# Four of eight plane evacuations moved from VectorE to ScalarE in a spectral stage

**Profile.** One profiled execution on the slowest core, in us unless ns is written; L12 is line 12 of the kernel. 1 busy time (PEld: TensorE's weight loads), 2 busy tenths in 40 slices (PEclk: granted clock), 3 DMA queues, 4 the chain that ended last, 5 costly groups with the idle time before them and its releaser, 6 DMA issues.

```text
span 6090.9 us, 80275 instructions
## 1 busy us (share of the span) xinstructions
PE 5425.3 (89%) x27160; PEld 3996.2 (66%) x27160; DVE 3585.3 (59%) x6883; ACT 1854.0 (30%) x2880; POOL 782.2 (13%) x613
## 2 busy tenths in 40 slices
PE   7798897988979889798898988989899898998988
PEld 4584865848658486575856758567585674856747
DVE  7554575546755467464674655646556475564754
ACT  2321413224142241422314223242332423314232
POOL 0200302003020030200202002030120301203011
PEclk9899998999989999899998999999999999999989
DMA  8358093681936819267192762927629186291852
GB/s 201 100 149 225 22 268 85 162 212 26 266 83 169 205 32 264 79 184 190 48 257 70 203 171 69 247 59 212 162 75 246 54 217 157 81 245 49 222 151 83
DMA packets 1382049, 913.38 MB, mean 150 GB/s; under 512 B 31640, under 2 KB 1276904, under 8 KB 1375336
## 3 DMA queue, kind: packets, MB, share of 16 engines
q1 hardware_dynamic: 1381608, 907.70, 57.4%
HBM read 454.59 MB, written 452.98 MB: 149 GB/s over the span
## 4 chain that ended last, share of the span: by engine, by line
issue 86%; POOL 10%; PE 2%; POOLq 0%; DVE 0%; ACT 0%; DVEq 0%; ACTq 0%
POOL area L901 2%; POOL area L897 2%; POOL area L905 2%; POOL area L915 2%; POOL area L909 1%; POOL area L947 1%; PE ps L740 1%; PE ps L680 0%; PE ps L681 0%; PE ps L696 0%; PE ps L697 0%; PE ps L627 0%; PE ps L728 0%; PE ps L646 0%; POOLq L900 0%
## 5 line engine op out<-in xcount | busy, mean ns | idle before, releaser
L897 POOL TENSOR_TENSOR area<-area 128x512 f32<-128x512 f32 (+1 forms) x96 | 128.1, 1334 | 4422.9 <-ACT area L805 4422.9
L740 PE MATMUL ps<-blk_o,area 98*128 98x128 f32 x6144 | 692.4, 275 | 0.0
L740 PEld LDWEIGHTS ps<-blk_o,area 98*128 98x128 f32 x6144 | 688.6, 192 | 0.0
L498 PE MATMUL ps<-image,band 128*128 128x384 f32 x1536 | 629.1, 491 | 0.0
L500 PE MATMUL ps<-image,band 128*128 128x381 f32 x1536 | 616.8, 483 | 0.0
L499 PE MATMUL ps<-image,band 128*128 128x381 f32 x1536 | 616.8, 483 | 0.0
L1151 DVE COPY area<-ps 128x512 f32<-128x512 f32 x128 | 125.4, 1017 | 807.2 <-PE ps L596 807.2
L1106 DVE SCALAR_TENSOR_TENSOR image<-ps,rstd,image 128x768 f32<-128x768 f32 x384 | 387.9, 1010 | 323.6 <-PE ps L500 323.6
L1109 DVE BATCH_NORM_STATS2 yparts<-image 128x6 f32<-128x384 f32 x1024 | 522.4, 552 | 17.5
L1285 DVE TENSOR_TENSOR image<-image,ps 128x1024 f32<-128x1024 f32 x384 | 469.1, 1222 | 105.4 <-PE ps L740 82.6
L499 PEld LDWEIGHTS ps<-image,band 128*128 128x128 f32 x1536 | 292.1, 190 | 203.2
(11 more groups left out here) (186 smaller groups left out, 9002.8 us busy)
## 6 DMA issues: line engine op xcount, KB each, us to landing
y_px<-image SPq DMA_DIRECT2D x512, 384.0 KB, 5.1
out<-image SPq DMA_DIRECT2D x256, 768.0 KB, 7.5
image<-x SPq DMA_DIRECT2D x192, 768.0 KB, 9.3
area<-y_px SPq DMA_DIRECT2D x96, 1024.0 KB, 12.5
area<-y_px SPq DMA_DIRECT2D x128, 512.0 KB, 9.0
area<-x SPq DMA_DIRECT2D x64, 768.0 KB, 8.4
x_px<-area SPq DMA_DIRECT2D x224, 192.0 KB, 3.1
area<-x_px SPq DMA_DIRECT2D x256, 128.0 KB, 2.5
```

Of the source, the lines that this page charges most:

```text
L498: mm(o, band[:, 1, :], x, start=True, stop=False)
L740: last = mm(o[:, :, :, i], turned[0:T, (2 * v + bank) * (w // 2) + i, :], blk_o[0:T, c:c + m, :], start=i == 0, stop=True, skip_group_chec ...
```

**Old kernel.**

| | before |
|---|---|
| time, median of 3 runs (lowest to highest) | 6096.11 us (6075.84 to 6098.14) |
| time of the profiled execution, and its span | 6093.12 us, 6090.9 us |
| busy TensorE (PE) | 5425.3 us, 89% |
| busy VectorE (DVE) | 3585.3 us, 59% |
| busy ScalarE (ACT) | 1854.0 us, 30% |
| busy GpSimd (POOL) | 782.2 us, 13% |
| `plane_2_out` on VectorE, line 1151 | 125.4 us, 128 copies of 1017 ns |
| reciprocals on VectorE, line 1159 | 323.5 us, 96 of 3370 ns |

**Computes.**

```python
x = x + L0_conv(_gn(x), ...)          # 3x3, one weight for all channels
x = x + L1_conv(_gn(x), ...)

def L1_conv(x, ...):
    x1 = _c1x1(x, conv1_w)                                   # 192 -> 48 channels
    x_0, x_05, x_1 = (x1[:, :C0], x1[:, C0:C1 - C0], x1[:, C1 - C0:C1])
    Fre = _frft2d(x_05.astype(C64), angle)                   # fractional planes
    mag, pha = (jnp.abs(Fre), jnp.angle(Fre))
    mag_out = _c1x1(_c3x3(mag * mask1, ...) * mask1 + _c1x1(mag * mask2, ...) * mask2, ...)
    pha_out = _c1x1(pha, pha_w, pha_b)
    ifrft = jnp.abs(_frft2d(lax.complex(mag_out * cos(pha_out), mag_out * sin(pha_out)), -angle))
    fre = jnp.fft.rfft2(x_1)                                 # Fourier planes
    ...
    return _c1x1(jnp.concatenate([x_0o, ifrft, x_1o], axis=1), conv2_w)
```

**Patch.** The evacuations of fractional units 4 to 7 move from VectorE's program, where they stood in pairs between `inverse(0)`, `inverse(1)`, `signs(0)` and `inverse(2)`, to ScalarE's loop over units. There `plane_2_out(u - 2)` now follows `plane_1_out(u)` from u = 6 on, and not only from u = 10 on; for u = 6 and u = 8 that is ahead of `squares(1)` and `squares(2)` of the same step. The bytes copied and their layout stay the same. A new semaphore counts ScalarE's four, and TensorE's wait for a free PSUM bank and `squares` wait on the one or the other.

```diff
@@ TensorE, plane_2(u) @@
                         if u - 4 < PAIRS:
-                            pe.wait_ge(S["plane_2_out_r"], n * PAIRS + u - 3)
+                            if u - 4 < 4:
+                                pe.wait_ge(S["plane_2_out_r"], n * 4 + u - 3)
+                            else:
+                                pe.wait_ge(S["plane_2_out_a"], n * 4 + u - 7)
@@ ScalarE @@
                 def plane_2_out(u):
                     p = u - PAIRS
                     act.wait_ge(S["plane_2"], pa + u + 1)
+                    if p < 0:
+                        nc.scalar.copy(re_im(0)[:, :, 2 * u:2 * u + 2, :],
+                                       ps[:, 2 + u % 4, :].rearrange("p (c r w) -> p r c w", c=2, r=2))\
+                            .then_inc(S["plane_2_out_a"], 1)
+                        return
                     nc.scalar.copy(re_im(1)[:, :, 2 * p:2 * p + 2, :],
...
                 def squares(j):
                     k, a, b = LOTS[j]
-                    act.wait_ge(S["plane_2_out_f" if k else "plane_2_out_r"], n * PAIRS + b // 2)
+                    if k:
+                        act.wait_ge(S["plane_2_out_f"], n * PAIRS + b // 2)
+                    elif b <= 8:
+                        act.wait_ge(S["plane_2_out_r"], n * 4 + b // 2)
+                    else:
+                        act.wait_ge(S["plane_2_out_a"], n * 4 + b // 2 - 4)
...
                 for u in range(2 * PAIRS):
                     plane_1_out(u)
-                    if u >= PAIRS + 2:
+                    if u >= 6:
                         plane_2_out(u - 2)
                     if u in (4, 6, 8):
                         squares((u - 4) // 2)
@@ VectorE @@
                 for u in range(4):
                     plane_2_out(u)
                 inverse(0)
-                plane_2_out(4)
-                plane_2_out(5)
                 inverse(1)
                 signs(0)
-                plane_2_out(6)
-                plane_2_out(7)
                 inverse(2)
                 signs(1)
                 inverse(3)
```

More of the change, by code:

```diff
@@ L262, in build @@
             "wide_in", "narrow_in", "wide_3", "narrow_3", "wide_4", "narrow_4", "mixed", "mixed_copied", "x1_stored", "bias_cleared",
-            "plane_1", "plane_1_out", "plane_2", "plane_2_out_r", "plane_2_out_f",
+            "plane_1", "plane_1_out", "plane_2", "plane_2_out_r", "plane_2_out_a", "plane_2_out_f",
             "squares", "square_sum", "magnitude", "inverse", "tangent", "arctan", "sign", "corner", "fold", "phase",
```

**After the run.** New time over old: 0.9968, so close to no change.

| | before | after |
|---|---|---|
| time, median of 12 runs each (lowest to highest) | 6088.92 us (6072.80 to 6108.37) | 6066.50 us (6062.29 to 6074.13) |
| profiled execution: time, span | 6093.12 us, 6090.9 us | 6065.27 us, 6063.5 us |

The kernel is faster by 0.32%: the ratio is 0.9968, with a 95% interval of 0.9955 to 0.9981. That is some 22 us, or 1.4 us for each of the 16 images.

What follows compares the result with a forecast made beforehand. VectorE's chain was taken to set the touched stage; of at most 3.7 us of copies per image, waiting for ScalarE left some 0.8 us, 13 us in all, giving 6083 us, 8 times in 10 between 6060 and 6102.

Steps and rivals of the forecast that it cites:

- VectorE's shorter chain: VectorE's work up to its last phase operation, less two pairs of copies: 0.8 us per image, 13 us in all.
- VectorE's chain sets the touched stage: Up to `turn_unit(0)`, VectorE works without a gap from 3253; TensorE stands idle 7.35 us until VectorE's last phase operation.
- ScalarE becomes the limit for lot 1: ScalarE squares lot 1 1.9 us late, behind unit 4's copy; reciprocal 1 ready near 3260.1, VectorE free near 3258.
- a copy occupies ScalarE for 0.75 us: Each moved copy takes ScalarE 0.75 us, estimated from a hop copy's 0.46 us and 0.60 us for scattered elements.
- some 0.8 us per image are left of the 3.7 us of copies: Of at most 3.7 us saved on VectorE, 0.8 us stays: lot 3 ready near 3271.85, against a start at 3272.69 before.
- everything behind VectorE's last phase operation only shifts in time: What VectorE saves in the touched stage shifts the rest of the image, some 0.8 us per image.

**Why the prediction was right on the time and wrong on the cause.**

**What was predicted.** 6083 us, a gain of 13 us, within 6060 to 6102, and most likely a change within 0.5%. The measured median is 6066.5 us, a gain of 22 us or 0.32% (0.19 to 0.45%). The time was in the range and moved the way that was forecast. The cause was another, so that the time came out in the range is luck: the 13 us were to come from VectorE's shorter chain, which gave 0.08 us per image, 1.3 us in all, and the traces show the rest in two later stages that the forecast left as they were. The forecast also started from 6096.11 us, the median of three runs; that of twelve is 6088.92 us.

**The main cause.** The four copies and their four register operations lengthened ScalarE's loop body from 335 to 343 instructions. In both kernels something holds the 317th instruction of that body by 0.28 us. Before, that was ScalarE's last copy of the way back (the transforms back to the image), for which TensorE waits; after, it is an instruction behind an earlier copy, where ScalarE has 2 us to spare. TensorE's last product of the way back so comes 0.28 us earlier. In the stage behind it, 64 transposes, TensorE had been granted 1.2 GHz for 3.41 us in nearly every image; now it stays at 2.4 GHz, and the stage takes 7.34 us and not 8.91. Together with 0.35 us of the way back these are 1.9 us per image. Three runs show it. Eight copies of one column that compute nothing, put into the kernel before so as to shift the places by eight, took 6069.2 us against 6088.5, with 7.34 us for the transposes. The change with eight redundant waits taken out, so that the places were the old ones, took 6082.3 us, ratio 0.9994 (0.9981 to 1.0008), with the hold back and the clock at 1.2 GHz early in the transposes of 13 images. The change with 0.34 us of other work ahead of that one copy took 6092.7 us, with the clock falling in 14 images.

**That VectorE's chain sets the touched stage**, the one up to `turn_unit(0)`, held: TensorE waits 7.10 us for VectorE's last phase operation after the change, 7.35 before.

**That ScalarE becomes the limit for lot 1**, the second of the groups of planes that are turned into magnitude and phase, because its squares now stand behind the first moved copy, held. The squares start at 3246.15 in the image shown, after that copy, and VectorE waits 2.16 us for the root, where the forecast was about 2.1.

**That a copy occupies ScalarE for 0.75 us** was near: it is 0.82 us from its start to the next one's (3245.33 to 3246.15), with 1.02 us for the whole copy.

**That some 0.8 us per image are left of the 3.7 us of copies**, because `inverse(3)`, the reciprocal of the last fractional lot, starts as soon as ScalarE has its input, 0.8 us earlier than before, failed; it was 0.08 us. Measured from the copy of unit 0, the last phase operation ends 41.90 us on, against 41.98 (means over the first 15 images). In the image shown the input was ready at 3261.80 and `inverse(3)` started at 3262.21: ScalarE did not set it, VectorE's own order did. From `inverse(1)` on VectorE has no gap, so the missing time is in its own instructions. The four copies that it lost were 3.4 us by their starts. The wait for lot 1 takes 2.16 us of that, and `signs(0)`, VectorE's two sign operations for lot 0, nearly another: its first operation took 0.36 us before and takes 1.27 us now, while GpSimd works on two SBUF inputs, which it did not do at that operation's start before. In every image of the three traces with the moved copies it took 1.26 to 1.29 us, and 0.36 us in every image of the two without. The first operation of `signs(1)` takes another 0.13 us. `signs(0)` in VectorE's timeline before:

```profile
3263.63 0.36 DVE L1163 TENSOR_SCALAR area<-area 128x512 f32<-128x512 f32 x1
3263.91 1.49 DVE L1164 TENSOR_SCALAR area<-area 128x512 f32<-128x512 f32 x1
```

GpSimd's timeline before, idle for 1.47 us until 3263.79:

```profile
3263.79 1.32 POOL L901 TENSOR_TENSOR area<-area 128x512 f32<-128x512 f32 x1 [1.47 <-DVE area L1159]
```

GpSimd's timeline after, at work from 3253.57 on, with `signs(0)` at 3253.84 (1.27 us) and 3255.03 (1.47 us):

```profile
3253.57 1.26 POOL L910 TENSOR_TENSOR area<-area 128x512 f32<-128x512 f32 x1 [3.73 <-ACT area L818]
3254.78 1.44 POOL L914 TENSOR_TENSOR area<-area 128x512 f32<-128x512 f32 x1
```

The forecast moved GpSimd's sum for lot 2 later with ScalarE's squares, and did not look at what VectorE would be doing at that time. The Trainium skill, "SBUF — State Buffer", Who interferes with whom, says that a copy or `tensor_scalar` of VectorE can take a port pair that it shares with GpSimd, and that the one that comes second blocks until the other is done. The trace agrees in size: from the start of the sign operation, 3253.84, to the end of GpSimd's instruction, 3254.83, it is 0.99 us, and 0.91 us were added. No run here moved GpSimd alone, so that the overlap is what lengthened the operation is argued from the times and not shown.

**That everything behind VectorE's last phase operation only shifts in time** failed as well, and it is the step that missed the cause. The way back and the transposes run the same instructions in the same order, but the hold kept to its place in ScalarE's program and met another instruction there, and the transposes, 8.91 us before, took 7.34 us at the higher clock.

**What stays open.** That the hold is the loading of ScalarE's code is likely and not shown. For it speaks that it keeps to one place of the program and that a packet of the instruction queue, 8192 bytes, follows its end by 0.6 to 1.0 us in every image of the five traces. The queue moves 195 or 196 such packets in a trace, and the profile does not tell for which engine. The Trainium skill, "Runtime: NRT & Kernel Launch", Instruction fetch mechanics, says that an engine fetches its next block of code by its own DMA queue while it runs the present one, and that crossing a block costs little that isn't hidden. Here a crossing, if it is one, is hidden after the change; before it, the two stages that it touched were 1.9 us per image longer. Over 16 images 1.9 us are 30 us, more than the 22 us between the medians, and the empty copies alone gained 19 us. The stage of the 1x1 mix, which waits for loads, was 0.4 and 0.9 us longer in those two traces than before. In the trace before, five images had the lower clock in the transposes and still took 375.4 to 375.8 us up to the next image's planes, where the median after is 375.6; their mix took 52.9 us on average, against 54.2 after. So a later stage seems to take back part of the price in some images. The mix scatters by more than these differences from image to image, so how much it takes back isn't settled.

**What to carry to other kernels.**

A gain of some tenths of a per cent need not come from what was changed: compare the two traces stage by stage, and where a stage that the change does not touch has another time, read its granted clock and the last instruction ahead of it. When instructions are added to an engine's loop or taken out, everything behind them sits at another place, and a control with the same number of empty instructions at that spot, or with as many redundant ones removed, tells the edit from its place. And work that moves to an engine ahead of what another engine waits for gains only if the order there has room: here 3.4 us of freed VectorE time became 0.08.

**What the runs showed of the hardware.**

- A ScalarE instruction at one place of a loop body of over 300 instructions was held by 0.28 us in every image of all five traces. After the change it stood ahead of a wait of 2.25 us, and the copy behind that wait was not later for it.
- TensorE fell from 2.4 to 1.2 GHz for 3.41 us at the start of the transposes although it had been at work nearly throughout: 58.72 us of way back with 57.80 us busy, and waits of 0.23 and 0.69 us in the last 2.5 us of it. Without the extra 0.28 us it did not fall in any image of two traces; with it, it fell in 13 to 15 of 16. The clock cost 1.57 us, over five times what the wait itself did.
- Evacuating 128x512 from PSUM with scattered writes (64 bytes apart in the kernel's layout) took ScalarE 1.02 us, as long as VectorE (1.03 us), while its hop copy of 128x512 to contiguous places took 0.59 us.
